# Row statistics made in the tails, weights loaded ahead, expert rows returned in four transfers, and layer 2's attention finished in its slots

## What was changed

**Statistics in the tails.** `ln_stats_vector` is cut into `variance_vector`, `rows_vector`, `inverse_vector` and `root_scalar`, each over tiles a to b. A stage now leaves to the next one the mean and inverse root of its first tiles: 8 after layer 1's and layer 2's attentions, 12 (`EARLY`) after the cross attentions, layer 2's ffn and layer 3's attention, all 16 after layer 1's ffn. The next stage normalises its first chunk at once, makes the statistics of the remaining tiles behind it, and roots them on ScalarE.

```
+def variance_vector(g, dve, a, b, spread, link):
+    bt, bn = g.bt[:, :, a:b], g.bn[:, a:b, :]
+    ...
+def rows_vector(g, dve, a, b, spread, link):
+    link(moments(g, dve, range(a, b)))
+    variance_vector(g, dve, a, b, spread, link)
+def inverse_vector(g, dve, a, b, rooted, nth, link):
+    dve.wait_ge(*rooted.at(0, nth))
+    link(dve.reciprocal(g.rstd[:, a:b], g.std[:, a:b]))
+def root_scalar(g, act, a, b, spread, rooted, nth):
+    act.wait_ge(*spread.at(0, nth))
+    act.activation(g.std[:, a:b], g.bt[:, 1, a:b], ACT.Sqrt, scale=1.0 / D, bias=g.eps[:, 0:1]).then_inc(rooted.sem, 1)
 
 # cross attention, ScalarE (ready is 8, 8 or 12)
-                ln_stats_scalar(g, act, NT, spread, rooted)
-                act.wait_ge(*shift_made.at(0, 1))
-                normalised(0)
+                if ready:
+                    normalised(0)
+                root_scalar(g, act, ready, NT, spread, rooted, 1)
 # cross attention, VectorE, after the additions of chunk 2 of 0 to 3
+                    if output_of(t) == NC - 2:
+                        dve.wait_ge(*bk.read(f"y1_{NC - 2}", 0))
+                        rows_vector(g, dve, 0, EARLY, spread, link)
 # layer 2's ffn, VectorE; its ScalarE has root_scalar ahead of tokens(0)
-                ln_stats_vector(g, dve, g.x, NT, spread, rooted, link)
                 normalised(0)
+                rows_vector(g, dve, EARLY, NT, spread, link)
                 normalised(1)
+                inverse_vector(g, dve, EARLY, NT, rooted, 1, link)
```

```
                 sp.wait_ge(*y_added.at(0, 16 * N))
-                sp.dma_start(g.x[:], g.moe_acc.rearrange("(t p) d -> p t d", p=P)).then_inc(landed.sem, 16)
-                sp.wait_ge(*landed.at(0, 16))
+                for c in range(NC):
+                    t = slice(c * TC, (c + 1) * TC)
+                    sp.dma_start(g.x[:, t, :], g.moe_acc.rearrange("(t p) d -> p t d", p=P)[:, t, :]).then_inc(landed[c].sem, 16)
+                for c in range(NC):
+                    sp.wait_ge(*landed[c].at(0, 16))
 # VectorE, at the end of the stage
+                for c in range(NC):
+                    dve.wait_ge(*landed[c].at(0, 16))
+                    ins = moments(g, dve, range(c * TC, (c + 1) * TC))
+                link(ins)
+                variance_vector(g, dve, 0, NT, spread, link)
+                inverse_vector(g, dve, 0, NT, rooted, 3, link)
```

```
+        DONE, LEFT, FINISH_AT = 8, 3, {12: (0, 1), 13: (2,), 14: (3,), 15: (4,), 16: (5,), 17: (6, 7)}
 # GpSimd
+                for n, t in enumerate(range(NT - LEFT, NT)):
+                    pool.wait_ge(*scaled.at(0, n + 1))
+                    pool.tensor_tensor(out[:, t, :], out[:, t, :], rg[:], ALU.mult).then_inc(grown.sem, 1)
+                    pool.wait_ge(*grown.at(0, n + 1))
+                    pool.tensor_tensor(g.x[:, t, :], g.x[:, t, :], out[:, t, :], ALU.add)
 # VectorE, at the end of a turn
+                    for t in FINISH_AT.get(j, ()):
+                        centre(t)
+                        ins = grow(t)
```

More of the change, by code:

```diff
@@ L158, in load, with load_ahead @@
     eng.dma_start(dst, src).then_inc(event.sem, 16)
+def load_ahead(sp, ahead, event):
+    for dst, src in ahead:
+        load(sp, dst[:], src, event)
+    if ahead:
+        sp.wait_ge(*event.at(0, 16 * len(ahead)))
 def opening(g, x):
@@ L1376, in stage_l0_ffn, with stage_l1_attn @@
             ev.end()
-def stage_l1_attn(g, w_qkv, w_out, alpha, beta, headsum):
+def stage_l1_attn(g, w_qkv, w_out, alpha, beta, headsum, ahead):
     nc = g.nc
@@ L1647, in _ @@
                         inverted(c - 1)
+                    if c == NC:
+                        for j in range(TC):
+                            dve.wait_ge(*bk.read(f"y{j}_1", 0))
+                        moments(g, dve, range(4))
                     if c < NC:
@@ L1707, in close_up @@
                                      1.0, None, ALU.mult)
-        first = [(cT, rows(ctxT)), (wk, rows(Wk)), (wq, rows(Wq))]
-        if kind == "exp":
-            first = [(cq, bq), (ck, bk_), (sg, sgn)] + first
-        if kind == "plain":
-            first = [(c[16 * h:16 * h + 16, :], b[32 * (h % 4):32 * (h % 4) + 16, :]) for h in range(8) for c, b in ((cqp, bq), (ckp, bk_))] + first
+        first = [(wk, rows(Wk)), (wq, rows(Wq)), (cT, rows(ctxT))] if kind == "plain" else []
         then = [(wv, rows(Wv))]
@@ L1718, in stage_ctx_attn @@
             then += [(sr, sgn_row)]
-        if kind == "mask":
-            first += [(mi, mask.rearrange("b o (t p) l -> p (b o t) l", p=P))]
         last = [(ro, bo)]
@@ L2224, in _ @@
             def _(sp):
-                load(sp, gm[:], gamma, first_in)
-                load(sp, bt[:], beta, first_in)
-                load(sp, rws[:], rows(rw), first_in)
                 for e in range(E8):
@@ L2526, in stage_l1_ffn, with stage_l2_attn @@
             ev.end()
[L2529 removed]
+def stage_l2_attn(g, Wq, Wk, Wv, bq, bk_, bv, Wo, bo, gamma, beta, causal, same_head, ahead):
     nc = g.nc
@@ L2865, in normalised, with centre, grow @@
                     dve.tensor_scalar(z[:, c % 2, t % TC, :], g.x[:, t, :], g.mean[:, t:t + 1], g.rstd[:, t:t + 1], ALU.subtract, ALU.mult).then_inc(z_made.sem, 1)
-                for t in range(NT):
-                    ins = dve.bn_stats(g.bn[:, t, :], g.x[:, t, :])
-                ins.then_inc(g.ev_bn.sem, 1)
-                dve.wait_ge(*g.ev_bn.at(0, 1))
-                statistics(0)
+                def centre(t):
+                    dve.scalar_tensor_tensor(out[:, t, :], out[:, t, :], g.mean[:, t:t + 1], rg[:], ALU.subtract, ALU.mult).then_inc(centred.sem, 1)
+                def grow(t):
+                    dve.wait_ge(*centred.at(0, t + 1))
+                    return dve.scalar_tensor_tensor(g.x[:, t, :], out[:, t, :], g.rstd[:, t:t + 1], g.x[:, t, :], ALU.mult, ALU.add)
                 for t in range(2 * TC):
@@ new lines, in _ @@
+                    if j == NT + 1:
+                        link(ins)
+                link(dve.bn_stats(g.bn[:, NT - 1, :], out[:, NT - 1, :]))
+                variance_vector(g, dve, DONE, NT, spread, link)
+                rows_vector(g, dve, 0, DONE, spread, link)
+                inverse_vector(g, dve, DONE, NT, rooted, 2, link)
+                dve.scalar_tensor_tensor(oshift[:, DONE:], g.mean[:, DONE:], -1.0, g.rstd[:, DONE:], ALU.mult, ALU.mult).then_inc(shift_made.sem, 1)
+                dve.wait_ge(*shifted.at(0, NC))
@@ L2978, in _ @@
             def _(sp):
-                load(sp, gus[:], rows(gu), gate_in)
-                load(sp, w[:], rows(W), w_in)
-                load(sp, v[:], V, w_in)
+                for dst, src in ((dq, DQ), (uq, UQ), (kr, KR), (qr, QR), (same, same_head), (nw, norm_w)):
+                    load(sp, dst[:], src, next_in)
+                for dst, src in ((dkv, DKV), (ukv, UKV)):
+                    load(sp, dst[:], rows(src), next_in)
             @block.tensor
@@ new lines, in program @@
+        with ExitStack() as outer:
+            nw, w3 = g.sb(outer, "nw", [P, 2 * P]), g.sb(outer, "w3", [P, 4 * P])
+            held, loads = ctx_tiles(g, outer, "plain", t["ctxT"], t["k_wq"], t["k_wk"], t["k_bq"], t["k_bk"])
+            with ExitStack() as ffn:
+                w, gus, v = (g.sb(ffn, n, [P, *x]) for n, x in (("w", (KD, D)), ("gus", (KD, t["i_gu"].shape[1])), ("v", (D,))))
+                with ExitStack() as inner:
+                    now, first = ctx_tiles(g, inner, "mask", t["ctxT"], t["h_wq"], t["h_wk"], None, None, mask=t["h_mask"])
+                    stage_l2_attn(g, t["g_wq"], t["g_wk"], t["g_wv"], t["g_bq"], t["g_bk"], t["g_bv"], t["g_wo"], t["g_bo"],
+                                  t["g_gamma"], t["g_beta"], t["causal"], t["same_head"], first)
+                    stage_ctx_attn(g, "mask", now, [(gus, rows(t["i_gu"])), (w, rows(t["i_w"])), (v, t["i_v"])], t["ctxT"],
+                                   t["h_wq"], t["h_wk"], t["h_wv"], t["zero_row"], t["h_wo"], t["h_bo"])
+                stage_l2_ffn(g, w, gus, v, nw, w3, t["j_dq"], t["j_uq"], t["j_dkv"], t["j_ukv"], t["j_qr"], t["j_kr"],
+                             t["same_head"], t["j_nw"])
+            stage_l3_attn(g, nw, w3, t["j_wo"], t["neg"], loads)
+            with ExitStack() as ffn:
+                w = g.sb(ffn, "w", [P, KD, D])
+                stage_ctx_attn(g, "plain", held, [(w, rows(t["l_w"]))], t["ctxT"], t["k_wq"], t["k_wk"], t["k_wv"], t["k_bv"], t["k_wo"], t["k_bo"])
+                stage_l3_ffn(g, w, out)
```

437 lines of the change are left out of this document (239 added, 198 removed).

## The computation

```
for layer in 0..3:
    x = x + attention(norm(x))            # a different kind in each layer
    x = x + cross_attention(norm(x), context)
    x = x + ffn(norm(x))
norm(x) = (x - mean(x)) / sqrt(var(x) + 1e-5)     # over the 256 numbers of a row
```

## The kernel as it stood

| | |
|---|---|
| median of three runs | 3352.23 us (3350.82 to 3352.44) |
| the profiled execution | 3346.68 us, of which span 3345.0 us |
| mean granted TensorE clock | 0.941 |
| TensorE busy | 2945.5 us, 88% of the span |
| VectorE, ScalarE, GpSimd busy | 1907.8, 1454.3, 1199.0 us |
| DMA moved | 114.51 MB, mean 34 GB/s |

### Profiler output for the unedited kernel

The page is one execution under the profiler, slowest core; times in us unless marked ns, Lnnn a source line. Parts: engine busy times, 40 slices in busy tenths (PEclk is TensorE's granted clock), DMA queues, the critical chain, the costliest instruction groups (busy, mean ns, idle before and its releaser), DMA issues. The chain is left out here.

```text
span 3345.0 us, 48804 instructions
## 1 busy us (share of the span) xinstructions
PE 2945.5 (88%) x18490; PEld 1975.2 (59%) x18490; DVE 1907.8 (57%) x3043; ACT 1454.3 (43%) x2382; POOL 1199.0 (36%) x995
## 2 busy tenths in 40 slices
PE   7879999999999998999998696899686878899877
PEld 6645555545555546878885465899565565344445
DVE  6655665656556655224227774556446758666575
ACT  3334444444444444333324264576432625355554
POOL 0136666666665670000004341566142403121232
PEclk9979999999999998999998797899798989799989
DMA  1100000000000002111100103777201000000000
GB/s 57 54 1 1 1 1 1 1 1 1 1 1 1 1 1 59 51 45 45 51 19 17 36 1 127 212 201 197 69 1 34 2 7 10 2 1 1 1 30 29
DMA packets 117082, 114.51 MB, mean 34 GB/s; under 512 B 22779, under 2 KB 102677, under 8 KB 116853
## 3 DMA queue, kind: packets, MB, share of 16 engines
q1 hardware_dynamic: 103125, 97.66, 9.4%
q0 software_dynamic: 7488, 9.48, 1.6%
q10 hardware_dynamic: 6240, 4.26, 0.4%
HBM read 100.81 MB, written 11.47 MB: 34 GB/s over the span
## 5 line engine op out<-in xcount | busy, mean ns | idle before, releaser
L787 POOL TENSOR_TENSOR acc<-acc,pf 128x512 f32<-128x512 f32 (+1 forms) x448 | 564.2, 1281 | 254.4 <-ACT pf L914 254.3
L971 DVE TENSOR_REDUCE mxa<-ps 128x1 f32<-128x512 f32 x512 | 327.2, 681 | 229.3 <-PE ps L833 227.4
L914 ACT ACTIVATE pf<-ps 128x512 f32<-128x512 f32 x512 | 278.0, 595 | 318.7 <-PE ps L808 293.4
L821 PE MATMUL ps<-pf,v 128*64 128x512 f32 (+1 forms) x1152 | 311.6, 619 | 0.0
L3648 ACT ACTIVATE pT<-ps 128x1024 f32<-128x1024 f32 (+1 forms) x192 | 154.2, 811 | 130.6 <-PE ps L3566 129.9
L3660 DVE TENSOR_REDUCE mx<-ps 128x2 f32<-128x1024 f32 (+1 forms) x192 | 175.1, 952 | 43.1 <-PE ps L3553 36.7
L1168 POOL TENSOR_TENSOR x<-x,ys 128x256 f32<-128x256 f32 x16 | 11.9, 742 | 508.8 <-DVE ys L1373 508.8
L833 PE MATMUL ps<-kH,qH 64*128 64x512 f32 x512 | 158.3, 442 | 23.7 <-DVE mc L979 18.5
L1786 POOL TENSOR_TENSOR e<-e,sm 128x1232 f32<-128x1232 f32 x48 | 108.0, 2249 | 172.5 <-DVE sm L2050 172.5
L2309 PE MATMUL ps<-xT,w1r 128*128 128x128 f32 x1248 | 148.3, 278 | 0.0
L2505 DVE TENSOR_TENSOR w_lo<-w2a,w_hi 128x2048 fp32r<-128x2048 f32 x39 | 89.4, 2293 | 101.6 <-ACT w_hi L2398 101.6
(11 more groups left out here) (558 smaller groups left out, 7379.6 us busy)
## 6 DMA issues: line engine op xcount, KB each, us to landing
w1r<-in_f_w SPq DMA_DIRECT2D x39, 1024.0 KB, 5.3
w_raw<-in_c_h SPq DMA_DIRECT2D x32, 512.0 KB, 3.6
w2a<-in_f_w SPq DMA_DIRECT2D x8, 1024.0 KB, 13.4
w_raw<-in_c_w SPq DMA_DIRECT2D x32, 128.0 KB, 2.3
x<-in_x SPq DMA_DIRECT2D x1, 2048.0 KB, 8.3
moe_rows<-rowbuf ACTq DMA_DIRECT2D x4, 512.0 KB, 7.8
moe_acc<-x ACTq DMA_DIRECT2D x1, 2048.0 KB, 9.5
x<-moe_acc SPq DMA_DIRECT2D x1, 2048.0 KB, 8.2
```

The lines of the kernel that those rows point to most:

```text
L787: pool.tensor_tensor(now[0:r, :], now[0:r, :], pf[0:r, n % RING, a, :], ALU.add).then_inc(added.sem, 1)
L821: ins = pe.matmul(g.bk(3)[SIDE[a], :], v[0:r, u // 2 % 2, t, u % 2 * P + a * HD:u % 2 * P + (a + 1) * HD], pf[0:r, n % RING, a, :], start= ...
L914: act.activation(pf[0:r, n % RING, a, :], g.bk(bk.bank[f"s{n}_{a}"])[0:r, :], ACT.Exp, bias=bias)\
L971: dve.tensor_reduce(mxa[:, q % 2, half, a, j:j + 1], g.bk(4 + a), AXX, ALU.max).then_inc(bk.release(f"m{q}_{i}_{a}"), 1)
```

## Measured

New time over old: 0.9882, so faster.

| | before | after |
|---|---|---|
| median of the timed runs | 3351.5 us (4, 3348.2 to 3352.4) | 3311.6 us (4, 3308.8 to 3314.2) |
| the profiled execution | 3346.7 us | 3314.2 us |
| its mean granted TensorE clock | 0.941 | 0.944 |

After over before is 0.9882, 95% interval 0.9865 to 0.9900. When the changed kernel was run again later (four executions, 3310.1 to 3312.9, median 3311.9), the ratio was 0.9886 (0.9866 to 0.9905). 3314 was forecast. Single executions of one kernel differ by 3 to 13 us, the medians of the two series of the changed kernel by 0.3.

The account below looks back on a forecast made before the run. Bound: TensorE idle in eight stretches between stages (104.5 us), waiting for statistics, unfinished additions or loads. Terms −35.4, clock −3, small pieces +0.4: −38, so 3308.7 from 3346.7; with 5.5 carried to the median, 3314; range 3299 to 3329.

Parts of the forecast that it names:

- the statistics that delay the loads: Layer 1's experts into layer 2's attention: statistics in the tail bring barrier and queued loads 2.9 later, so +3.0.
- the wait on bank 5: Layer 2's ffn: layer 3's weight products take banks 5, 6, 7 before the first outputs, making TensorE 4.0 late.
- the +4.0 for layer 2's attention: Layer 2's attention: tail +0.9 together with the turns' 3.05 makes it 4.0 longer.
- some 1.35 come through to the scores: Layer 2's attention, turn 12: of two tiles and a reciprocal (2.2), some 1.35 delay the scores.
- the 1.0 for the variance in turn 10: Layer 2's attention, turn 10: the variance lies beside the moved addition of beta on GpSimd and costs 1.0.
- turn 15, with fewer waits, 0.7: Layer 2's attention, turn 15: fewer waits to cover the inserted tile, so 0.7 comes through.
- The tail: End of layer 2's attention: VectorE and GpSimd follow one another (8.4), tail 16.05 against 15.15, +0.9.
- the clock, −3: TensorE's 1.2 GHz stretches after gaps at the boundaries: shorter gaps win 3 us, within bounds 0 and −13.
- rival C: Slower: the low clock outlives boundaries and reaches a TensorE-bound loop; gain gone from 76 us, 3369 with 110; chance 0.03.
- B: Moved is not hidden: transfers served in turn, layer 2's turns longer, heads lose more; +14, 3328; chance 0.17.
- D: The change does not do what it says: another wait stands at nearly each boundary; 3352; chance 0.03.
- A: More comes back: GpSimd and VectorE overlap in layer 2's tail (−4.4), TensorE stays at 2.4 GHz (−8); 3302; chance 0.14.

Follow-up runs that it names:

- the run without them: Changed kernel with the statistics of the returned expert rows moved back from the tail of layer 1's experts to the head of layer 2's attention: 3307.9 us.

## Afterwards

### Why the prediction was right, term by term

| step | forecast | measured |
|---|---|---|
| layer 1 into the cross attention | −6.2 | −6.5 (first copy of tokens 10.4 to 3.9) |
| into the experts | −6.3 | −6.4 (last matmul to logits 14.2 to 7.8) |
| into layer 2's attention | +3.0 | +2.0 (to the barrier +3.2, behind it −1.2) |
| its turns, inserts | +3.05 | +1.0 (turn 10 0, turn 12 0.2, turn 15 0.75) |
| its tail | +0.9 | −0.6 (15.6 to 15.0) |
| into its cross attention | −5.8 | −6.0 (keys' copy 11.9 to 5.8) |
| layer 2's ffn, head and new wait | −1.5 | −1.8 (the stage 55.0 to 53.2) |
| products' block | −9.9 | −10.1 (last matmul of the ffn to the first score) |
| into layer 3's cross attention | −7.5 | −7.7, and its old end +0.6 |
| into layer 3's ffn | −5.2 | −4.9 (the stage 32.9 to 28.1) |
| sum | −35.4 | −40.4 |
| clock and small pieces | −2.6 | +9.2 between these two executions; +0.4 between the medians |

The spans differ by 32.5. Of that, 1.3 arose before the first changed stage, so the unlisted rest is +9.2. It is located: +4.6 in layer 3's score loop, +3.0 behind the keys of layer 3's cross attention, and +2.1 in layer 2's attention before turn 10, where nothing was inserted; all other places together −0.5. Matched matmul by matmul the two loops of scores run level and part in steps of 1.2 to 1.4 us.

The boundaries came out as argued: by the trace of the changed kernel what ended last was read correctly at all eight (the four into layer 2's attention and the cross attentions were also tested by an edit), and two forecasts that went against the change held, the statistics that delay the loads (+3.2 to the barrier, and the run without them) and the wait on bank 5 (2.26, and with the 1.6 of the products 3.9 of my 4.0). Two signs were given too narrowly: the gap ahead of layer 3's cross attention is 4.8, not 2 to 4, and that wait 2.26, not "some 3 to 4".

Two terms were wrong, and they nearly cancel. First, the +4.0 for layer 2's attention, which came out as +0.4. The steps that failed are "some 1.35 come through to the scores" for turn 12 and the 1.0 for the variance in turn 10. Turn 12 cost 0.2: I credited 0.85 of waiting against the 2.2 put in, but VectorE's three waits in a turn of the kernel before (0.34, 0.71 and 0.91) are 2.0 together, and they cover nearly all of it. Turn 10 cost nothing that the matmuls show. For "turn 15, with fewer waits, 0.7" the trace has 0.75: that was right. The tail was over-priced too, +0.9 against −0.6. The lock is real (0.94 against 0.44), but I added the whole of both engines' work, 8.4, and the stretch took 6.8. The Trainium skill (SBUF — State Buffer, "Who interferes with whom") calls it "an exclusive lock". The trace agrees that each engine waits for the other (GpSimd too takes 0.78 to 0.99 instead of 0.72), but not that the whole durations add up: six operations of each kind alone are 6 x 0.44 + 6 x 0.72 = 7.0, and they ran in 5.6 (2561.57 to 2567.16). The lower end had a slip besides: side by side the terms give 7.35 + 4.4 + 0.3 = 12.05, not 12.75. The forecast does not rest on it.

Second, the clock, −3. At the gaps the step holds (in the stage behind the first, 23.9 us at 1.2 GHz became 17.1), but I priced the boundaries alone and took the loops as untouched, from a window inside the experts at 0.99. The loops of layers 2 and 3 do have such stretches, and they move when the work before them moves. That was rival C in small: with the gaps' gain in it, the clock and all small pieces came to +0.4 between the medians and +9.2 between the two profiled executions, where −2.6 was forecast, and not to 76.

A third choice held by luck as much as by reason. I carried the 5.5 us by which the profiled execution lay below the median. It lies in the same spread: nine executions of the kernel before beside the last experiments run from 3341.5 at a mean grant of 0.943 to 3354.4 at 0.937.

Of the rivals, B and D are refuted by the traces: the transfers were not served in turn, and the inserts came through with 1.0 in all. Of A, the first half had the right size (layer 2's attention 3.6 below the forecast, A has 4.4), but mostly for another reason: turns that cover their inserts, and an overlap that is only partial (8.4 became 6.8, not 4.4). Its second half, TensorE kept at 2.4 GHz, did not come.

What stays open is what sets the grant inside the loops. TensorE was busy for nine tenths of the time ahead of the low piece shown, as in the whole loop (296.14 of 327.60). In the last 3.40 us before the fall it was busy for 2.54; but between 2894.20 and 2897.60 it was busy for 2.49 and no fall followed.

### What to carry to other kernels

A stage's head starts when the later of statistics and weights is there; move both, or expect little from either (of the 20 us that three heads gained, each half undone gave back 14 to 19). Work put into a tail is free only if nothing stands in the queue behind the barrier that it delays: with a load there, first move the load (−8.3). To tell whether an insert costs anything, match the instructions of two traces one by one, and at an equal amount of time at 1.2 GHz: two sums over the whole stretch hid 1 us behind 1.5 us of clock. And a sum of local terms forecast the boundaries to a few tenths each (two of them to 1.0 and 1.5), but this kernel, bound by TensorE, had 3 to 5 us of its own in the grant of its clock: edits of that size have to be judged by their stage.

### What the hardware showed that was not expected

- TensorE fell to 1.2 GHz inside a loop in which nine tenths of the time are busy: 0.50 for 6.80 us, after 10.20 at 1.00 of which 9.17 were busy. The Trainium skill (TensorE: Matmul & The Clock Gate, "What's actually happening") ties the level to how busy the engine has been lately. Behind the gaps the trace agrees (0.67); why these pieces fell and others as busy did not, no run here shows.
- Keeping TensorE busy in the gaps bought no time: the grant was 0.93 instead of 0.67 behind the first, 0.64 instead of 0.76 behind the second. What a microsecond at 1.2 GHz costs depends on the place: 3.4 of them cost 1.5 in the turns of layer 2's attention, where TensorE sets the pace; 16.5 fewer of them between the barrier and the turns won 2.4.
- Eight tensor_scalar took 4.07 beside two memsets of GpSimd (0.95 and 0.97), and 2.67 without them; the same memsets beside bn_stats cost nothing (5.32 for sixteen).
